# Quantisation steps of a convolution output: turned before the reciprocal, kept through small DMAs, with a new order at the change of stage

### What does this kernel compute?

```python
x = x + _L0_ffn_ref(_L0_cond_ref(x, cond_128, ...), ...)      # x: 128 x 32 x 512
x = x + _L1_ffn_ref(_L1_cond_ref(x, cond_128, weight, c_weight, fside), w1, w2, w3)

# _L1_cond_ref: grouped convolution along the last axis (9 taps, 4 groups) plus a bias
# _L1_ffn_ref (dim 512, hidden 1376):
def act_quant(x):
    scale = 127.0 / clip(max(abs(x), axis=-1, keepdims=True), EPS, None)
    return clip(round(x * scale), -128.0, 127.0) / scale
def bitlinear(x, w):
    return act_quant(x) @ weight_quant(w).T
h = silu(bitlinear(x, w1)) * bitlinear(x, w3)
return bitlinear(h, w2)
```

### What does the change do?

Before, VectorE computes per tile, on 4 partitions (batch), the step, a block-diagonal copy of it (`stepd`), its reciprocal and a copy of that repeated over phases; TensorE multiplies `stepd` by a column of ones (the step by token row, put into `step`) and transposes the reciprocals. After it, VectorE computes the step already repeated over phases in one instruction; TensorE transposes the steps alone; VectorE inverts them behind the transpose, into `scl`, which keeps them for all tiles by (channel, phase) partition. What stage 2 needs by row is fetched from `scl` by four small DMAs for each half of the tiles and inverted once for each half. The buffers `zb`, `zqn` and `zs` move, so that they overlap other buffers of stage 2 than before (`zs` none). At the change of stage, the orders on TensorE, VectorE, ScalarE and SyncE are new, the products of tile 2 come before the waits, and the wait for all turned tiles stands behind tile 3 on TensorE; the last `turn_z` stands behind the first `turn_g`.

```diff
@@ -102,18 +102,20 @@
         xt = cut(2 * H).rearrange("p (s r c) -> p s r c", s=2, r=PH)
         xs = cut(2 * H).rearrange("p (s n) -> p s n", s=2)
         x1p = [cut(TB * (Q + 2)).rearrange("p (b q) -> p b q", b=TB) for s in range(2)]
-        cut(720)
-        zs = cut(TB * Q).rearrange("p (b q) -> p b q", b=TB)
-        zb = [cut(TB * Q).rearrange("p (b q) -> p b q", b=TB) for s in range(2)]
-        zqn = cut(TB * Q).bitcast(BF16).rearrange("p (s n) -> p s n", s=2)
-        ctxb = cut(BATCH)
-
+        late = used[0]
         used[0] = 0
         gate = cut(2 * HID).rearrange("p (s n) -> p s n", s=2)
         g = cut(2 * HID).rearrange("p (s n) -> p s n", s=2)
         gmag = cut(HID)
         gq = cut(HP).bitcast(BF16).rearrange("p (s n) -> p s n", s=2)
         hT = cut(HK * P).bitcast(BF16).rearrange("p (s k c) -> p s k c", s=2, k=HK)
+
+        gq1_at, hT0_at, hT1_at = 5 * HID + HP // 2, 5 * HID + HP, 5 * HID + HP + HK * P // 2
+        zb = [region[:, a:a + TB * Q].rearrange("p (b q) -> p b q", b=TB) for a in (hT0_at, gq1_at)]
+        zqn = region[:, hT1_at:hT1_at + TB * Q].bitcast(BF16).rearrange("p (s n) -> p s n", s=2)
+        ctxb = region[:, hT1_at + TB * Q:hT1_at + TB * Q + BATCH]
+        assert late <= 5 * HID and TB * Q <= HID // 2 and TB * Q + BATCH <= HK * P // 2
+        zs = sb("zs", [P, TB * Q], FP32)[:].rearrange("p (b q) -> p b q", b=TB)
         weff = [sb(f"weff{n}", [P, PH, H], FP32R) for n in range(2)]
@@ -130,11 +132,8 @@
         x1s = [sb(f"x1s{n}", [P, TB, Q + 2], FP32R) for n in range(2)]
         zmax = sb("zmax", [P, TB], FP32)
         mraw = sb("mraw", [TB, CH], FP32)
-        step1 = sb("step1", [TB, CH], FP32)
-        scale = sb("scale", [TB, CH, PH], FP32)
-        scale1 = sb("scale1", [TB, CH], FP32)
-        stepd = sb("stepd", [TB, TB, CH], FP32)
-        ones4 = sb("ones4", [TB, 1], FP32)
+        stepb = sb("stepb", [TB, CH, PH], FP32)
+        scl = sb("scl", [P, TB, TILES], FP32)
         ft_sb = x1_all[:, 0:4, :]
...
@@ -310,6 +308,13 @@
                 sp.dma_start_transpose(zq_all[:, t].rearrange("p n r -> p (n r)").rearrange("p (b m) -> p b m", b=TB),
                                        zqn[:, t % 2]).then_inc(z_turned[t % 2], 16)
+            def move_scales(half, b):
+
+                if b == 0:
+                    sp.wait_ge(scl_done, TILES // 2 * (half + 1))
+                cols = slice(TILES // 2 * half, TILES // 2 * (half + 1))
+                sp.dma_start(step[b * CH:(b + 1) * CH, cols], scl[0:P:PH, b, cols]).then_inc(scl_moved, 16)
+
             for t in range(TILES):
                 s = t % 2
                 sp.wait_ge(x1_done, t + 1)
@@ -322,7 +327,9 @@
                     sp.dma_start(xs[:, s], x[t + 2].rearrange("p r q -> p (r q)")).then_inc(x_loaded[s], 16)
                 if t >= 4:
                     turn_z(t - 4)
-            for t in range(TILES - 4, TILES):
+                if 20 <= t < 20 + TB:
+                    move_scales(0, t - 20)
+            for t in range(TILES - 4, TILES - 1):
                 turn_z(t)
             def store(t):
@@ -332,12 +339,15 @@
             def turn_g(u):
                 sp.dma_start_transpose(hT[:, u], gq[:, u, :]).then_inc(hT_done[u], 16)
+            sp.wait_ge(gq_done, 1)
+            turn_g(0)
+            turn_z(TILES - 1)
             for s in range(2):
                 sp.wait_ge(z_turned[s], 16 * (TILES // 2))
-            sp.wait_ge(gq_done, 1)
-            turn_g(0)
             sp.wait_ge(gq_done, 2)
             turn_g(1)
+            for b in range(TB):
+                move_scales(1, b)
             with sp.Fori(1, TILES // 2 - 1) as k:
                 for u in range(2):
...
@@ -569,15 +578,15 @@
             split_x1(TILES - 2)
             add_bias(TILES - 3)
-            act.wait_ge(steps_kept, TILES - 8)
+            act.wait_ge(step_ready, 1)
             row_factors(0, 0)
             row_factors(0, 1)
             silu(0, 0, 0)
             add_bias(TILES - 2)
             split_x1(TILES - 1)
             silu(0, 0, 1)
+            silu(0, 0, 2)
             add_bias(TILES - 1)
-            silu(0, 0, 2)
             silu(0, 1, 0)
             def evacuate_last():
@@ -604,8 +613,10 @@
             silu(0, 1, 2)
             round_g(0, 1)
             row_factors(1, 1)
-            act.wait_ge(steps_kept, TILES)
-            with act.Fori(1, TILES // 2 - 1) as k:
+            act_step(1, 0)
+            act_step(1, 1)
+            act.wait_ge(step_ready, 2)
+            with act.Fori(2, TILES // 2 - 1) as k:
                 act_step(k, 0)
                 act_step(k, 1)
             for c in range(NC):
@@ -713,15 +724,8 @@
                 V.tensor_reduce(mraw[:], ps[0:TB, 7, 0:P].rearrange("p (c r) -> p c r", r=PH), AX.X,
                                 ALU.max).then_inc(mraw_done, 1)
                 dve.wait_ge(mraw_done, t + 1)
-                V.tensor_scalar(step1[:], mraw[:], EPS, 1.0 / 127.0, ALU.max, ALU.mult).then_inc(step_done, 1)
-                dve.wait_ge(step_done, t + 1)
-                V.tensor_tensor(stepd[:], step1[:].rearrange("p (one c) -> p one c", one=1).to_broadcast([TB, TB, CH]),
-                                ident[0:TB, 0:TB].rearrange("p (b one) -> p b one", one=1)
-                                .to_broadcast([TB, TB, CH]), ALU.mult)
-                V.reciprocal(scale1[:], step1[:]).then_inc(scale1_done, 1)
-                dve.wait_ge(scale1_done, t + 1)
-                V.tensor_copy(scale[:], scale1[:].rearrange("p (c one) -> p c one", one=1)
-                              .to_broadcast([TB, CH, PH])).then_inc(scale_done, 1)
+                V.tensor_scalar(stepb[:], mraw[:].rearrange("p (c one) -> p c one", one=1).to_broadcast([TB, CH, PH]),
+                                EPS, 1.0 / 127.0, ALU.max, ALU.mult).then_inc(step_done, 1)
             def low_x1(t):
                 dve.wait_ge(xhigh_done, t + 1)
@@ -734,9 +738,9 @@
             def quantise_z(t):
                 dve.wait_ge(srep_mm, t + 1)
-                V.tensor_tensor(zs, zb[t % 2], ps[:, 6, P:P + TB].rearrange("p (b one) -> p b one", one=1)
-                                .to_broadcast([P, TB, Q]), ALU.mult).then_inc(zs_done, 1)
-                V.tensor_copy(step[:, t:t + 1], ps[:, 6, P + TB:P + TB + 1]).then_inc(steps_kept, 1)
+                V.reciprocal(scl[:, :, t], ps[:, 6, P:P + TB]).then_inc(scl_done, 1)
+                dve.wait_ge(scl_done, t + 1)
+                V.tensor_tensor(zs, zb[t % 2], scl[:, :, t:t + 1].to_broadcast([P, TB, Q]), ALU.mult).then_inc(zs_done, 1)
                 dve.wait_ge(zs_done, t + 1)
                 if t >= 2:
                     dve.wait_ge(z_turned[t % 2], 16 * (t // 2))
@@ -789,8 +793,16 @@
                 if t + 1 < TILES:
                     x_low(t + 1)
+            def keep_steps(half):
+
+                cols = slice(TILES // 2 * half, TILES // 2 * (half + 1))
+                dve.wait_ge(scl_moved, 16 * TB * (half + 1))
+                V.reciprocal(step[:, cols], step[:, cols]).then_inc(step_ready, 1)
+
             for t in range(1, TILES):
                 dve_step(t)
+                if t == 26:
+                    keep_steps(0)
             def gated(k, u, c):
                 t = 2 * k + u
@@ -855,34 +867,34 @@
             dve.wait_ge(w_free, 2 * PH + WPARTS)
             quantise_z(TILES - 5)
             add_residual(TILES - 1)
+            row_scale(TILES - 4)
             low_x1(TILES - 2)
-            row_scale(TILES - 4)
             absmax_z(TILES - 3)
             gated(0, 0, 0)
             quantise_z(TILES - 4)
             row_scale(TILES - 3)
+            absmax_z(TILES - 2)
             low_x1(TILES - 1)
             gated(0, 0, 1)
-            absmax_z(TILES - 2)
+            gated(0, 0, 2)
+            scale_g(0, 0)
             quantise_z(TILES - 3)
             row_scale(TILES - 2)
-            gated(0, 0, 2)
-            scale_g(0, 0)
+            absmax_z(TILES - 1)
+            gated(0, 1, 0)
             quantise_z(TILES - 2)
-            absmax_z(TILES - 1)
             row_scale(TILES - 1)
-            gated(0, 1, 0)
-            quantise_z(TILES - 1)
-            dve.wait_ge(steps_kept, TILES)
-            for s in range(2):
-                dve.wait_ge(z_turned[s], 16 * (TILES // 2))
             V.memset(gq[:, :, HID:HP], 0.0)
             quantise_g(0, 0)
             gated(0, 1, 1)
+            quantise_z(TILES - 1)
             gated(0, 1, 2)
             scale_g(0, 1)
             quantise_g(0, 1)
-            with dve.Fori(1, TILES // 2 - 1) as k:
+            dve_step2(1, 0)
+            dve_step2(1, 1)
+            keep_steps(1)
+            with dve.Fori(2, TILES // 2 - 1) as k:
                 dve_step2(k, 0)
                 dve_step2(k, 1)
             dve_step2(TILES // 2 - 1, 0)
@@ -991,9 +1003,8 @@
                     mm(ps[:, 7, W_AT:W_AT + parts], ones[:], wsum[:, w, 0:parts], start=True, stop=True).then_inc(w_total_mm, 1)
             def spread_scale(t):
```

(36 more changed lines are left out.)

### Where does the old version spend its time?

One profiled execution on the slowest core, in us unless ns is written; L12 is line 12 of the kernel. 1 busy time (PEld: TensorE's weight loads), 2 busy tenths in 40 slices (PEclk: granted clock), 3 DMA queues, 4 the chain that ended last, 5 costly groups with the idle time before them and its releaser, 6 DMA issues.

```text
span 487.8 us, 7371 instructions
## 1 busy us (share of the span) xinstructions
PE 464.4 (95%) x2079; PEld 286.8 (59%) x2095; DVE 374.7 (77%) x815; ACT 259.2 (53%) x468; POOL 23.8 (5%) x87
## 2 busy tenths in 40 slices
PE   4998999999999999999796999999999999999996
PEld 3465667667677777777553555555555555555553
DVE  5674688887678887677667788888888888888885
ACT  5357778788746775434433434543455445544551
POOL 3000000000000000000000000000000000000000
PEclk9889999999999999999979999999999999999999
DMA  7685468965654555564321354334433444344432
GB/s 250 199 312 178 124 140 213 272 145 143 152 140 110 142 143 148 149 125 127 78 29 33 71 93 102 77 87 91 102 84 80 91 102 96 79 91 91 102 79 88
DMA packets 104345, 60.48 MB, mean 124 GB/s; under 512 B 68723, under 2 KB 92531, under 8 KB 104196
## 3 DMA queue, kind: packets, MB, share of 16 engines
q1 hardware_dynamic: 101700, 51.77, 43.9%
q10 hardware_dynamic: 2624, 8.46, 4.9%
HBM read 28.01 MB, written 8.39 MB: 75 GB/s over the span
## 4 chain that ended last, share of the span: by engine, by line
PE 88%; DVE 5%; DMA 3%; ACT 2%; issue 1%; SPq 1%; ACTq 0%
PE ps L1025 29%; PE ps L1040 15%; PE ps L950 15%; PE ps L981 14%; PE ps L970 5%; PE ps L995 2%; DMA region<-x_all 1%; PE ps L974 1%; PE ps L935 1%; PE ps L923 1%; DVE x_all L733 1%; DVE x1s L728 1%; SPq L317 1%; PE ps L987 1%; DMA x_all<-in_cond_ops 1%
## 5 line engine op out<-in xcount | busy, mean ns | idle before, releaser
L1025 PE MATMUL ps<-up_q,zq_all 128*128 128x464 bf16 (+1 forms) x768 | 156.3, 359 | 2.9 <-DMA zq_all<-region 2.8
L1025 PEld LDWEIGHTS ps<-up_q,zq_all 128*128 (+1 forms) x768 | 86.9, 114 | 67.6 <-issue 5.5
L950 PE MATMUL ps<-weff,xr 128*128 128x512 f32 x384 | 100.7, 411 | 0.1
L567 ACT ACTIVATE region<-region,gst 128x1376 f32<-128x1376 f32 x31 | 44.8, 1446 | 103.6 <-DVE gst L817 103.6
L950 PEld LDWEIGHTS ps<-weff,xr 128*128 128x128 f32 x384 | 73.3, 191 | 25.4 <-issue 9.6
L981 PE MATMUL ps<-x1s,toep 128*128 128x512 f32 x288 | 77.0, 412 | 2.7 <-DVE x1s L728 2.7
L1040 PE MATMUL ps<-down_q,region 128*128 128x512 bf16 (+1 forms) x336 | 78.0, 379 | 1.5 <-ACT region L591 0.5
L802 DVE SCALAR_TENSOR_TENSOR region<-ps,rowdeq,region 128x464 f32<-128x464 f32 (+1 forms) x96 | 66.1, 689 | 3.8 <-PE ps L1025 3.5
L559 ACT ACTIVATE region<-ps,rowdeq 128x464 f32<-128x464 f32 (+1 forms) x96 | 56.5, 633 | 16.3 <-PE ps L1025 16.0
L805 DVE TENSOR_REDUCE gmax<-region 128x1 f32<-128x464 f32 (+1 forms) x96 | 60.5, 631 | 3.3
L981 PEld LDWEIGHTS ps<-x1s,toep 128*128 128x128 f32 x288 | 52.6, 191 | 14.8 <-issue 2.8
(11 more groups left out here) (140 smaller groups left out, 379.2 us busy)
## 6 DMA issues: line engine op xcount, KB each, us to landing
region<-in_xT SPq DMA_DIRECT2D x32, 256.0 KB, 3.0
region<-in_x SPq DMA_DIRECT2D x32, 256.0 KB, 3.1
region<-x_all SPq DMA_DIRECT2D x128, 64.0 KB, 2.2
out<-x_all SPq DMA_DIRECT2D x56, 128.0 KB, 1.7
x_all<-in_fw ACTq DMA_DIRECT2D x4, 688.0 KB, 6.5
zq_all<-in_fw ACTq DMA_DIRECT2D x4, 688.0 KB, 6.1
x_all<-in_fw ACTq DMA_DIRECT2D x5, 512.0 KB, 5.8
x_all<-in_fT SPq DMA_DIRECT2D x4, 256.0 KB, 5.7
```

The costliest lines, as they stand in the source:

```text
L567: nc.scalar.activation(gmag, g[:, u, :], ACT.Copy, bias=MAGIC, scale=gst[:, u, 2:3]).then_inc(gmag_done, 1)
L950: last = mm(o, xr[s][xn][:, r, :], weff[wn][:, r, :], start=(r == 0 and n == 0), stop=(r == PH - 1 and n == 2))
L1025: last = mm(ps[:, bank + half, 0:width], zq_all[:, t, :, r], up_q[half][:, r, c0:c0 + width], start=(r == 0), stop=(r == PH - 1))
```

### How long did it take before?

| what | value |
|---|---|
| median of 3 runs | 489.22 us (489.14 to 489.85) |
| profiled execution, its own time | 489.58 us |
| span in its trace | 487.8 us |
| TensorE matmul busy | 464.4 us (95%) |
| TensorE weight load busy | 286.8 us (59%) |
| VectorE busy | 374.7 us (77%) |
| ScalarE busy | 259.2 us (53%) |
| TensorE on the chain that ended last | 88% |
| mean granted clock | 0.986 of full speed |

### Faster or slower?

The kernel now needs 3.1% less time.

The changed kernel takes 474.21 us (median of 4 runs, 473.71 to 475.27), the kernel before 489.54 us beside it (489.14 to 490.14): a ratio of 0.9689, with a 95% interval of 0.9667 to 0.9710, or 15.3 us less.

A forecast was written before the change was run, and what follows sets the result against it. The prediction took TensorE to bound both stages. From 489.2 us it took 6.7 us for stage 1 and 9.2 us for the change of stage, giving 473.3 us, with a range of 470 to 478.5 us.

The forecast's parts named there:

- the first wait: Change of stage: TensorE's 2.61 us wait for the scale; an up product put there should keep the clock up.
- way to a slower kernel: Change of stage: TensorE stalls, clock low longer, stage 2 held up; 8.5 us more there, 491 us; chance of slower 0.04.
- the likeliest case: Whole kernel: 6.7 us less in stage 1 and 9.2 us less at the change of stage, giving 473.3 us.

### Why was the prediction right?

The main cause of the 15.3 us: TensorE bounds the kernel (its matmuls are busy for 95% of the span before and 96% after), and the change takes work out of its queue in stage 1 (6.2 us) and waits out of it at the change of stage (5.3 us, and some 2.6 us at a lowered clock). Each half was measured alone. The new way to the steps in the old order took 480.65 us beside 489.36 us, 8.7 us less; the new order with the old way to the steps took 482.77 us, 6.6 us less. That these add up to the 15.3 us so exactly is luck: in the traces, from the second convolution on, they brought 9.8 and 7.6 us, and the whole change 15.8 us, since both shorten the change of stage. Both had the new places of the buffers, whose own effect wasn't measured.

1. Forecast: 0.24 us less for each of 28 tiles, 6.7 us, by the product with the ones that leaves TensorE. Measured: stage 1 gave 7.84 us. With the product put back alone stage 1 took 6.17 us more, 0.22 us per tile, so that term was right, the last 0.02 us being the transpose's own. The other 1.67 us were missing from the sum. Of them 1.39 us come from VectorE's shorter way to the step (189.50 us with the product put back alone, 190.89 us with the new order and the whole old way): in the kernel before TensorE waited 1.4 us for it, in four tiles of stage 1. The forecast named that effect, said that TensorE should never wait there, which came true, and gave it no figure. The last 0.28 us came with the new order and places of the buffers.

2. Forecast: the change of stage shrinks by 9.2 us, to 22.5 us, with some 21 us of work and 1.5 us of waits. Measured: from 32.12 to 23.25 us, 8.87 us less (both with the 0.37 us of the last mixing's bias product, which the forecast left out). TensorE's waits in the timeline went from 7.70 us (2.61, 0.51, 0.15, 1.59 and 2.84) to 2.36 us, 5.3 us less; work at the lowered clock cost some 2.6 us (an up product 3.29 instead of 1.73 us, a convolution 3.45 instead of 2.38 us); the four products with the ones that left this stretch are some 0.9 us. That the late place of the wait for the last turned tile is worth something is shown: with that wait alone put ahead of tile 2's second up product, TensorE stood 4.41 us, and the kernel took 478.79 us, 4.6 us more. In the order of before, at another point of the queue, the wait was 2.84 us.

3. Forecast: an up product put into the first wait should keep the clock up. The clock stayed at 1.00, but that the up product did it is not shown. With that first wait put back alone (1.83 us) the clock stayed up as well, and the kernel took 475.91 us; with all orders of before, the same 1.83 us were followed by a mean granted clock of 0.66 over 5 us. At the change of stage the clock fell in both traces with the old order and stayed up in all five with the new one that have no long wait in it, so the order may well be the cause. But the clock goes both ways without any such difference: ahead of the first convolution, in the same code, a wait of 2.27 us was followed by 0.68 in one trace and a wait of 2.40 us by 1.00 in another. So how much of the 2.6 us is the order's stays open.

4. Missing from the forecast's sum: 0.9 us lost in stage 2. The small DMAs themselves cost TensorE nothing that can be seen. But the second half of the steps is inverted on VectorE behind the rounding of tile 3's hidden values, which waits for ScalarE, while ScalarE's next SiLU waits for the inversion. With the inversion one instruction sooner, alone, ScalarE's 1.19 us and TensorE's 0.75 us of waiting were gone, and the stretch to the end took 215.76 instead of 216.73 us. The kernel's own time, 474.68 us, shows no gain by that; these 0.97 us are less than its runs scatter. The forecast had named the late inversion as part of the way to a slower kernel, and gave it nothing in the likeliest case.

5. The sum, 6.7 + 9.2 = 15.9 us, came within 0.6 us of the measured 15.3 us. That it came so close is luck, because errors cancel: 1.1 us too little in stage 1, against 0.3 us too much at the change of stage and 0.9 us not counted in stage 2. These three parts make 7.84 + 8.87 - 0.92 = 15.8 us in the traces; the start of the span, which moves from trace to trace, took 1.49 us of it back there.

6. The strongest way to a slower kernel, that TensorE stalls again and the clock is low for longer, needed TensorE to stand still more than before. Its waits there went from 7.70 to 2.36 us; the longest are for ScalarE's evacuation of the last convolution (1.38 us), which had itself waited 4.03 us for VectorE, and for VectorE's gating (0.73 us). So VectorE looks like the next limit of this stretch: it is busy for 8.63 of the 10 us from 240 us on, TensorE for 8.49. No run tried a faster VectorE there.

### What carries over to other kernels?

Where one engine is busy without a gap, a tiny instruction in every tile costs its slot: 0.22 us each for a product with one column, 6.17 us over a stage. Count slots from start to start. At a hand-woven change of stage, look at what each wait is really for, and put the wait behind all work that doesn't need its result; and when a late step moves off one engine's path, look who waits for it next in the queue of another (here 0.9 us in the trace). Compare parts of a trace from a common point inside it, since the first 50 us differed by up to 2.3 us between traces.

### What did the hardware show that I had not expected?

An idle time of TensorE of 1.83 us in the same place of the queue was followed by a granted clock of 0.66 over 5 us in the order of before (an up product 2.07 us, the convolution 3.61 us) and by 1.00 in the new order with that one wait put back (1.76 and 2.44 us). It goes both ways even where nothing around it differs: ahead of the first convolution 2.27 and 2.69 us of idle time were followed by 0.68 and 0.74 over 5 us in two traces, and 2.08 to 2.40 us by 1.00 in the other six. The Trainium skill, in "TensorE: Matmul & The Clock Gate", section "What's actually happening", says that the same kernel can run a different number of matmuls at the low clock from run to run. The spread of the first part between traces fits that, though these are traces of different kernels with the same work there: the clock came back at different times, and its mean from 25 to 30 us was 0.78 in the kernel before and 0.51 in the changed one.

A wait of 4.41 us, for the last turned tile, cost more than itself: from 255 to 260 us the clock was at 0.50, half of full speed, its level of 1.2 GHz, and the two up products behind the wait took 5.62 us instead of 3.46.

The eight DMAs that fetch the steps move 2.0 KB each and land 2.1 us (median) after their issue, about as long as the 64 KB shuffles with 2.2 us. "DMA: Bandwidth & Descriptors" of the Trainium skill, in the section "Anatomy of one DMA — SWDGE (gpsimd) path", gives a fixed part of about 2.0 us for one DMA, though for another path than SyncE's queue; the 2.1 us here are close to it.
